# Graph layers: neighbour product before the gather, and the order of the weight splits around it

**Profile.** One profiled execution on the slowest core, in us unless ns is written; L12 is line 12 of the kernel. 1 busy time (PEld: TensorE's weight loads), 2 busy tenths in 40 slices (PEclk: granted clock), 3 DMA queues, 4 the chain that ended last, 5 costly groups with the idle time before them and its releaser, 6 DMA issues.

```text
span 1931.7 us, 28984 instructions
## 1 busy us (share of the span) xinstructions
PE 1889.8 (98%) x8737; PEld 1526.6 (79%) x8737; DVE 1572.8 (81%) x2062; ACT 598.2 (31%) x700; POOL 729.1 (38%) x331
## 2 busy tenths in 40 slices
PE   6999989999999999999999999999999999999999
PEld 6887777777777777777777777777777777777777
DVE  6665778988888888888888888888888888888886
ACT  5242236232322323232322322323222323232321
POOL 1125444433333333333333333333333333333330
PEclk8999989999999999999999999999999999999999
DMA  4121211222222222222222222222222222222211
GB/s 149 44 58 36 82 44 55 99 82 81 81 82 83 80 87 87 77 86 87 87 87 87 79 84 78 85 78 85 87 84 79 87 87 87 87 86 77 84 57 49
DMA packets 46925, 153.46 MB, mean 79 GB/s; under 512 B 5504, under 2 KB 5629, under 8 KB 46516
## 3 DMA queue, kind: packets, MB, share of 16 engines
q1 hardware_dynamic: 46900, 153.13, 24.1%
HBM read 151.83 MB, written 1.28 MB: 79 GB/s over the span
## 4 chain that ended last, share of the span: by engine, by line
PE 93%; DVE 3%; ACT 1%; DMA 1%; issue 1%; POOL 1%; DVEq 0%; SPq 0%; ACTq 0%
PE psum L1413 30%; PE psum L1412 29%; PE psum L1414 29%; PE psum L1471 2%; PE psum L1626 2%; DMA xm<-x 1%; PE psum L1434 1%; POOL w_lo L593 0%; DVE h L1273 0%; DVE h L1276 0%; DVE bn L1014 0%; DVE h L1024 0%; DVE h L1262 0%; DVE work L1279 0%; DVE h L1330 0%
## 5 line engine op out<-in xcount | busy, mean ns | idle before, releaser
L1360 DVE SCALAR_TENSOR_TENSOR h<-psum,attn,h 125x512 f32<-125x512 f32 x819 | 606.1, 747 | 226.6 <-PE psum L1414 219.5
L1412 PE MATMUL psum<-w_hi,r_hi 128*125 128x512 f32 x1606 | 635.6, 396 | 5.5 <-DVE h L1360 2.8
L1413 PE MATMUL psum<-w_hi,r_lo 128*125 128x512 f32 x1606 | 637.4, 397 | 0.0
L1414 PE MATMUL psum<-w_lo,r_hi 128*125 128x512 f32 x1606 | 636.0, 396 | 0.0
L670 POOL TENSOR_TENSOR t_all<-raw 128x1024 f32<-128x1024 f32 x126 | 305.1, 2421 | 786.6 <-DVE unit_lo L989 664.4
L1412 PEld LDWEIGHTS psum<-w_hi,r_hi 128*125 128x125 f32 x1606 | 299.5, 187 | 84.3 <-DVE h L1360 3.7
L1413 PEld LDWEIGHTS psum<-w_hi,r_lo 128*125 128x125 f32 x1606 | 298.8, 186 | 74.9
L1414 PEld LDWEIGHTS psum<-w_lo,r_hi 128*125 128x125 f32 x1606 | 298.4, 186 | 74.8
L1413 PE MATMUL psum<-unit_hi,r_lo 128*125 128x512 f32 x882 | 347.6, 394 | 0.0
L1412 PE MATMUL psum<-unit_hi,r_hi 128*125 128x512 f32 x882 | 347.2, 394 | 0.0
L1414 PE MATMUL psum<-unit_lo,r_hi 128*125 128x512 f32 x882 | 345.9, 392 | 0.0
(11 more groups left out here) (204 smaller groups left out, 1246.4 us busy)
## 6 DMA issues: line engine op xcount, KB each, us to landing
raw<-L_ffn_value_weight SPq DMA_DIRECT2D x252, 512.0 KB, 3.7
raw<-L_mix_w_qkv SPq DMA_DIRECT2D x3, 1024.0 KB, 9.2
raw<-L_gnn_Wr_t SPq DMA_DIRECT2D x3, 1024.0 KB, 12.8
raw<-L_gnn_Wl_t SPq DMA_DIRECT2D x3, 1024.0 KB, 6.9
raw<-L_ffn_value_weight SPq DMA_DIRECT2D x2, 1024.0 KB, 4.7
xm<-x SPq DMA_DIRECT2D x1, 1250.0 KB
h<-x SPq DMA_DIRECT2D x1, 1120.0 KB
out<-xm SPq DMA_DIRECT2D x5, 224.0 KB
```

Of the source, the lines that this page charges most:

```text
L1360: dve.scalar_tensor_tensor(out=h[:, t, :], in0=bank_at(PAIR_BANK[name])[0:TP, :], scalar=weight(p, kind, t), in1=h[:, t, :], op0=ALU.mult, ...
L1412: pe.matmul(dest, lhs[0], rhs[0], start=start, stop=False, **more)
L1413: pe.matmul(dest, lhs[1], rhs[0], start=False, stop=False, **more)
L1414: return pe.matmul(dest, lhs[0], rhs[1], start=False, stop=stop, **more)
```

**Starting point.**

| | before |
|---|---|
| median of 3 runs | 1935.49 us (1931.99 to 1935.77) |
| profiled execution | 1933.75 us, span 1931.7 us |
| PE busy | 1889.8 us (98%) |
| DVE busy | 1572.8 us (81%) |
| POOL busy | 729.1 us (38%) |
| ACT busy | 598.2 us (31%) |
| chain that ended last | PE 93%, DVE 3%, ACT 1%, DMA 1% |

**Computes.**

```python
xn = layernorm(x)                                  # x: 625 x 512
h, residual = xn, 0                                # graph part, 3 layers
for Wl, bl, Wr, g, b in params:                    # weights 512 x 512
    s   = segment_sum(h[src], dst, 625)            # 10,625 edges
    agg = s / maximum(count(dst), 1)
    h   = residual + agg @ Wl.T + bl + h @ Wr.T
    h   = residual = prelu(layernorm(h) * g + b, a)
x  = x + h + attention_mix(xn)                     # linear attention, 8 heads
x2 = layernorm(x)                                  # expert part, 128 experts
attn = softmax(scales / (|x2 - positions| + 0.1))
x  = x + einsum('btn,btd,nde->bte', attn, x2, value_weight) @ out_W.T + out_b
```

**Change tried.** The order of the two products of a layer is turned: `pL = h @ Wl` first, split like any other result, and then `adj` gathers the rows of `pL` straight into the layer's output banks, not transposed. The split of `h` itself and the split of the sums are gone. `Wl` now comes ahead of `Wr` in the order of stages, a third split slot is added in a tile that the layers leave free, and the splits, loads and steps are put in another order.

```diff
-    def stage_r(l):
-        return 4 + 2 * l
     def stage_l(l):
-        return 5 + 2 * l
+        return 4 + 2 * l
+    def stage_r(l):
+        return 5 + 2 * l
+    def w_slot(s):
+        return s % 2 if s < 4 or s == stage_out else (s - 4) % 3
...
-    graph_jobs = [("zR", 0, i) for i in range(T)]
+    graph_jobs = [(name, 0, i) for i in range(T) for name in ("pL", "zR")]
...
-    take(graph_jobs, (6, 7))
+    take(graph_jobs, (5, 6, 7))
...
-    LAYER_STEPS = [("add", 0), ("stats", 0), ("add", 1), ("stats", 1), ("norm", 0), ("add", 2), ("norm", 1),
-                   ("add", 3), ("add", 4), ("hT", 0), ("stats", 2), ("hT", 1), ("stats", 3), ("norm", 2),
-                   ("zR", 0), ("stats", 4), ("norm", 3), ("zR", 1), ("hT", 2), ("norm", 4), ("zR", 2),
-                   ("hT", 3), ("hT", 4)]
+    LAYER_STEPS = [("add", 0), ("stats", 0), ("norm", 0), ("add", 1), ("stats", 1), ("hT", 0), ("norm", 1),
+                   ("add", 2), ("stats", 2), ("hT", 1), ("norm", 2), ("pL", 0), ("add", 3), ("stats", 3),
+                   ("zR", 0), ("hT", 2), ("norm", 3), ("pL", 1), ("add", 4), ("stats", 4), ("zR", 1),
+                   ("hT", 3), ("norm", 4), ("pL", 2), ("zR", 2), ("hT", 4), ("pL", 3), ("zR", 3),
+                   ("pL", 4), ("zR", 4)]
...
 # SyncE: stage 5 ahead of x, stage 8 ahead of the last layer's rows
+            load_stage(5)
             sp.wait_ge(bank_full, after("qT", T - 1))
             sp.dma_start(xm, x.rearrange("(t p) n -> p t n", p=TP)).then_inc(x_again, 16)
-            for s in range(5, 8):
+            for s in range(6, 8):
                 load_stage(s)
+            load_stage(8)
             for l in range(2, LAYERS):
...
 # GpSimd
+            split_stage(stage_l(0))
             split_stage(stage_r(0))
...
+            for i in range(T):
+                mixed(i)
+            split_stage(stage_l(1))
             for l in range(1, LAYERS):
+                split_stage(stage_r(l))
                 pool.wait_ge(layer_rows_loaded[l % 2], 48 * (l // 2 + 1))
-                split_stage(stage_r(l))
-                for step, i in LAYER_STEPS:
-                    if step == "norm":
-                        h_lo(l, i)
-                    elif step == "hT":
-                        h_bias(l, i)
-                split_stage(stage_l(l))
+                for i in range(T):
+                    h_bias(l, i)
+                split_stage(stage_l(l + 1))
+            split_stage(PRE + 1)
...
 # ScalarE
-            for i in range(T - 1):
+            for i in range(T):
                 mo_rms(i)
-            act.wait_ge(bank_full, after("mo", T - 1))
-            for i in range(T):
-                h_hi(0, i)
-            mo_rms(T - 1)
-            split_stage(stage_l(0))
+            p_hi(0, 0)
+            split_stage(stage_l(1))
+            for i in range(1, T):
+                p_hi(0, i)
...
             for l in range(LAYERS):
...
+                split_stage(stage_r(l + 1))
...
-                split_stage(stage_r(l + 1))
                 for step, i in LAST_STEPS if last else LAYER_STEPS:
...
+                    elif step == "pL":
+                        p_hi(l + 1, i)
...
-                    if (step, i) == ("norm2", 2):
-                        split_stage(PRE + 1)
-                if not last:
-                    split_stage(stage_l(l + 1))
+                    if (step, i) == ("pL", 4):
+                        split_stage(stage_l(l + 2))
...
 # TensorE
+            def neighbour_job(l, i):
+                pe.wait_ge(bank_free, after("hT", l, i))
+                tile_product(start_job(("pL", l, i))[0:TP, :], h_c, i, weights(stage_l(l))).then_inc(bank_full, 1)
+            def gather(i, part_adj, part_p, j, start=False, stop=False):
+                return pe.matmul(layer_bank(i)[0:TP, :], adj[part_adj][:, j, i * TW:i * TW + TP],
+                                 p_r[part_p][:, j, :], start=start, stop=stop, skip_group_check=True)
...
-            for i in range(T):
-                sum_source(0, i)
-                if i == 0:
-                    root_job(0, 2)
+            for i in range(1, T):
+                neighbour_job(0, i)
+                root_job(0, i)
             for l in range(LAYERS):
-                root_job(l, 3)
-                root_job(l, 4)
...
+                for i in range(T):
+                    gather(i, 0, 0, 0, start=True)
...
+                    gather_tile(0)
+                    gather_tile(1)
+                    gather_tile(2)
                     turn(0)
-                    layer_tile(T - 1)
+                    gather_tile(3)
+                    gather_tile(4)
                     turn(1)
+                    pe.wait_ge(stage_split, stage_l(l + 1) + 1)
+                    neighbour_job(l + 1, 0)
                     pe.wait_ge(stage_split, stage_r(l + 1) + 1)
...
                     root_job(l + 1, 0)
+                    for i in range(1, T):
+                        if i + 1 < T:
+                            turn(i + 1)
+                        neighbour_job(l + 1, i)
+                        root_job(l + 1, i)
```

More of the change, by code:

```diff
@@ L52, in gps_kernel, with stage_l @@
     stage_k, stage_v, stage_q, stage_o = range(4)
+    def stage_l(l):
+        return 4 + 2 * l
     def stage_r(l):
-        return 4 + 2 * l
-    def stage_l(l):
         return 5 + 2 * l
+    def w_slot(s):
+        return s % 2 if s < 4 or s == stage_out else (s - 4) % 3
     PRE = 4 + 2 * LAYERS
@@ L140, in gps_kernel @@
     take(mix, [(n + 3) % BANKS for n in range(BANKS)])
-    graph_jobs = [("zR", 0, i) for i in range(T)]
+    graph_jobs = [(name, 0, i) for i in range(T) for name in ("pL", "zR")]
     for l in range(1, LAYERS):
-        graph_jobs += [("hT", l, 0), ("hT", l, 1), ("zR", l, 0), ("zR", l, 1), ("hT", l, 2), ("zR", l, 2),
-                       ("hT", l, 3), ("hT", l, 4), ("zR", l, 3), ("zR", l, 4)]
-    graph_jobs += [("x2T", i) for i in range(T)] + [("d", 1)]
-    take(graph_jobs, (6, 7))
+        graph_jobs += [("hT", l, 0), ("hT", l, 1), ("pL", l, 0), ("zR", l, 0), ("hT", l, 2), ("pL", l, 1),
+                       ("zR", l, 1), ("hT", l, 3), ("pL", l, 2), ("zR", l, 2), ("hT", l, 4), ("pL", l, 3),
+                       ("zR", l, 3), ("pL", l, 4), ("zR", l, 4)]
+    take(graph_jobs, (5, 6, 7))
+    take([("x2T", i) for i in range(T)] + [("d", 1)], (6, 7))
     JOB = {name: n for n, name in enumerate(JOBS)}
@@ L152, in after @@
         return JOB[name] + 1
-    SPLIT = [n for n in JOBS if n[0] in ("xrT", "v", "kN", "qT", "cw", "hT", "x2T")]
+    SPLIT = [n for n in JOBS if n[0] in ("xrT", "v", "kN", "qT", "cw", "hT", "pL", "x2T")]
     def hi_after(*name):
         return SPLIT.index(name) + 1
-    SUMS = [((0,), slice(0, SA)), ((1,), slice(0, SA)), ((0, 1), slice(SA, TT)),
-            ((2,), slice(0, SA)), ((3,), slice(0, SA)), ((2, 3), slice(SA, TT))]
-    LAYER_STEPS = [("add", 0), ("stats", 0), ("add", 1), ("stats", 1), ("norm", 0), ("add", 2), ("norm", 1),
-                   ("add", 3), ("add", 4), ("hT", 0), ("stats", 2), ("hT", 1), ("stats", 3), ("norm", 2),
-                   ("zR", 0), ("stats", 4), ("norm", 3), ("zR", 1), ("hT", 2), ("norm", 4), ("zR", 2),
-                   ("hT", 3), ("hT", 4)]
+    LAYER_STEPS = [("add", 0), ("stats", 0), ("norm", 0), ("add", 1), ("stats", 1), ("hT", 0), ("norm", 1),
[3 more added lines that the diff above has]
+                   ("pL", 4), ("zR", 4)]
     LAST_STEPS = [("add", 0), ("stats", 0), ("add", 1), ("stats", 1), ("norm", 0), ("add", 2), ("norm", 1),
@@ L249, in rows @@
             return [a[0:TP, :].rearrange("p (t n) -> p t n", t=T) for a in R[n]]
-        xr_c, s_c, x2_c = cols(0), cols(0), cols(0)
-        kn_r, q_c, h_r = rows(1), cols(1), rows(1)
+        xr_c, x2_c = cols(0), cols(0)
+        kn_r, q_c, p_r = rows(1), cols(1), rows(1)
         cw = [a[:, 0:J * D].rearrange("p (j n) -> p j n", j=J) for a in R[0]]
         acc_c = cols(1)
-        def sum_part(a, n):
-            chunks, at = SUMS[n]
-            return a[:, chunks[0]:chunks[-1] + 1, at]
         split_w = [[sb(f"w{n}_{part}", [128, K, D], F32R) for part in ("hi", "lo")] for n in range(2)]
+        split_w.append([a[:, 0:K * D].rearrange("p (k n) -> p k n", k=K) for a in R[0]])
         layer_rows = sb("layer_rows", [TP, 2, 3, D])
@@ L318, in gps_kernel @@
         s_hl = [a[:, 0:NS].rearrange("p (s k a n) -> p s k a n", s=4, k=HALF, a=2) for a in R[1]]
-        pos_hl = [a[:, NS:NS + K * EXPERTS].rearrange("p (k n) -> p k n", k=K) for a in R[1]]
+        pos_hl = [R[2][1][:, 3 * BW + n * BW:4 * BW + n * BW].rearrange("p (k n) -> p k n", k=K) for n in range(2)]
         psum = ctx.enter_context(nc.psum_tensor("psum", [128, BANKS * BW], F32))
@@ L353, in degree_psum @@
             return psum[0:TP, first:first + 2]
[L356 to L361, removed]
         layer_bank = bank_at
@@ L410, in gps_kernel @@
         cnt_max_ready = sem("cnt_max_ready")
-        sums_full = sem("sums_full")
-        sums_hi = sem("sums_hi")
```

(114 more changed lines are left out.)

14 lines of the change are left out of this document (removed).

**Predicted.** TensorE was taken to set the pace in the three graph layers, with short waits on VectorE. Terms -1.0 - 1.5 + 1.8 + 0.7 = 0.0 us gave no change, 1935 us, range 1928 to 1941.

**After the run.** The kernel needs nearly the same time, 0.28% more.

The change made the kernel slower: 1939.08 us (median of 13 runs) against 1932.97 us, a ratio of 1.0028 with a 95% interval of 1.002 to 1.0036. That is 5.4 us more by the ratio. The profiled execution after took 1940.17 us.

What follows compares the result with a forecast made beforehand.

Steps and rivals of the forecast that it cites:

- That TensorE's work stays the same: Graph layers: matmul work does not change; 50 gather matmuls, 11.75 us, replace old sums of 11.7 us; only order moves.
- First boundary, 1.5 us less: First layer boundary: tile 0's normalisation straight behind its statistics, about 44 us in all, 1.5 us less.
- Second boundary, 1.8 us more: Second layer boundary: GpSimd's two back-to-back weight splits hold VectorE's normalisation of tile 0, adding 1.8 us.
- The collision: Second boundary's and last layer's gather starts: two GpSimd splits, some 9.2 us, against tile 0's normalisation; 1.8 and 2 us more.
- Last layer, 0.7 us net: Last layer: 2 us more from back-to-back splits, less a later hold of 1.3 us that goes away; net 0.7 us more.
- Layer 0 earlier by 1 us: Layer 0: no wait for the high parts of h, so the first finished layer tile comes about 1 us earlier.
- The named way to slower: Both later stages: split pairs delay every normalisation, 4.6 us each, ending at 1942 us; slower by over 0.2% had chance 0.24.

**Why the prediction was wrong.**

The forecast was no change, 1935 us; the measured median is 1939.08 us, 5.4 us slower by the ratio.

**The main cause is that the new order leaves TensorE without work while VectorE makes the first two tiles of the new h; GpSimd's back-to-back weight splits make the same gap longer.** A layer boundary is the stretch from the first layer add (VectorE's step on a finished output tile) of one layer to that of the next. With the low parts of four weight splits cut from 128x2048 to 128x16 in both kernels, the old order took 43.04 and 43.03 us per boundary and the new one 44.83 and 44.82, so the order costs 3.6 us. The splits held VectorE in both kernels. Cut short, they gave the old kernel 3.9 us back by the trace (135.31 to 131.37 us from the first layer add to the last distances) and the changed kernel 6.5 us (142.36 to 135.84), so the change adds 2.6 us of hold. The rest is 1.5 us at the tail (from the last normalised tile to the last distances of the expert part), in a stretch that ran at half clock, and 0.7 us less in the last layer. 3.6 + 2.6 + 1.5 - 0.7 = 7.0, the 7.05 us by which the profiled executions differ there.

- **That TensorE's work stays the same: right.** 50 gather matmuls of 0.23 us replace sums of 11.7 us, and with VectorE's chain shortened by the PReLU of two tiles a boundary took 42.3 us, less than the old one.
- **First boundary, 1.5 us less: wrong, this is the step that failed.** It became 1.76 us longer, 44.85 against 43.09 us. The forecast took the old length, 45.60 us with about 3 us to save, from one window (188.60 to 234.20 us) that takes in the GpSimd hold of the second boundary: with the split cut short that boundary took 43.03 us. In the first boundary of the old order TensorE had only 0.75 us idle, so hardly anything could be won. This old length is about 2.5 us of the miss; the other 0.85 us is the new length, 44.85 us where about 44 was forecast. The new order opened a gap. The first tile's chain on VectorE, from layer add to new h, runs from 175.35 to 179.95 us, 4.6 us. After the first finished tile TensorE has two gather tiles of nine matmuls each, about 4.2 us, ahead of its first turn (the transposes of that tile's new h), where the old order had three layer tiles of twelve, about 8.4 us. It waited 0.63 us at the first turn and 1.07 us at the second. The second wait has a cause of its own: VectorE's chain for the second tile took 5.97 us, since the low part of tile 0's turned h now stands ahead of that tile's normalisation, and with VectorE's wait of 0.84 us for ScalarE it put the normalisation off by 1.43 us (181.56 to 182.99). An estimate from these numbers is that VectorE's old sequence there would take the second wait away, as 1.43 us is more than 1.07. No run changed VectorE's sequence alone or set the first turn a gather tile later, so how much of the 3.6 us lies in the order of the products itself stays open.
- **Second boundary, 1.8 us more: right in kind, too small.** It was 3.17 us. The collision came as foretold: L1231, the first step of a tile's normalisation, took 4.39 us instead of 0.75, held by the second of two splits until that ended at about 225.8 us. Shortening the splits brought 48.74 us to 44.82, so the hold there costs 3.9 us; the old kernel's costs 2.5. The collision is thus worth 1.4 us net, and the other 1.8 us are the new order, as in the first boundary. With the two splits of the last layer's `Wr` and the second expert moved to other places, and all work kept, the kernel took 1935.48 us, 1.0008 of the kernel before.
- **What lets one engine hold the other.** Under a running GpSimd split the layer add L1220, which reads PSUM and one SBUF tile, kept its 0.75 us at 220.20, while L1231, with two inputs in SBUF, did not end until 0.55 us after the split did (226.32 against 225.77). The Trainium skill, page "SBUF — State Buffer", section "Who interferes with whom", has that rule: a VectorE instruction with two SBUF inputs contends with a GpSimd one that reads SBUF, with at most one input and outside the two-port modes it does not, and the loser blocks for the whole instruction. This trace agrees, with 0.75 us against 4.39 us.
- **Last layer, 0.7 us net: right in size.** It was 0.58 us: 2.57 us of holds on the first tile (41.17 us, and 38.60 with the splits cut short), less 1.33 us at the tail, where a normalisation of 1.88 us took 0.55, and less 0.65 us that the new order saves there at equal splits (38.60 against 39.25).
- **Not foreseen: 1.5 us ahead of the last distances.** The granted clock was 0.61 from 312 to 316 us, so TensorE spent most of that stretch at the lower of its two levels, 1.2 GHz, and matmuls of 512 columns followed each other after 0.43 us instead of 0.23. TensorE had waited 1.98 us shortly before. With filler matmuls in the waits the granted clock was 1.00 and the stage took 6.04 us instead of 7.60. But it also took 6.08 us in the new order with the two splits moved, and 6.04 us with the PReLU of two tiles left out, both without filler. So the price of the half clock there is 1.5 us, but it is not shown that the change always pays it. The same filler in the second boundary kept the clock at 1.00 and won 0.26 us only, since VectorE set the pace there.
- **Layer 0 earlier by 1 us: not shown.** The add came 0.38 us earlier in the profile, less than the 2 us by which it varies among runs of the same code.
- **The named way to slower, both pairs of splits delaying every normalisation and 1942 us, had the right collision.** It left out the order, the larger part: 3.6 us, against 2.6 us of added hold.

**What to carry to other kernels.**

Before a sum takes a stage's length as the baseline, read every instance of that stage: here one boundary of 45.6 us hid a hold of 2.5 us that the other, at 43.1 us, did not have. When a reordering keeps the matmul count, add up what TensorE can still run between a tile's end and the next thing that needs that tile, and set it against the other engine's chain for one tile. Look in that chain for a step that itself waits for a third engine, like the 0.84 us here. Keep long GpSimd operations out of the stretch where VectorE works alone on the chain with two SBUF operands; where the place is forced, one that TensorE can cover costs less.

**What the runs showed beside that.**

The softmax's tail has two outcomes in kernels that are the same there. In the profile after, GpSimd's first weight difference (L639) started 0.07 us ahead of VectorE's two splits and ran through; timeline of GpSimd and VectorE:

```profile
328.22 2.40 POOL L639 TENSOR_TENSOR t_all<-raw 128x1024 f32<-128x1024 f32 x1 [14.77 <-DVE r_lo L948]
...
328.29 6.76 DVE L948 TENSOR_TENSOR w_lo<-raw,w_hi 128x1024 fp32r<-128x1024 f32 x2
```

In the kernel with the moved splits GpSimd's instruction, shown as starting 0.05 us ahead, took 3.52 us instead of 2.40, and VectorE's two took 4.55 us instead of 6.76:

```profile
323.06 3.52 POOL L644 TENSOR_TENSOR t_all<-raw 128x1024 f32<-128x1024 f32 x1 [13.25 <-DVE r_lo L953]
...
323.11 4.55 DVE L953 TENSOR_TENSOR w_lo<-raw,w_hi 128x1024 fp32r<-128x1024 f32 x2
```

The stretch from the last distances to the first pair product is then 21.14 us instead of 23.54. Both lengths occur, one in each profile: about 23.5 us in those of the kernels before and after, of the old order with short splits and of the run without two tiles' PReLU, and about 21.1 us in those with short splits, with moved splits and with filler. Kernels in the new order show both, the two profiles of the old order only the longer. These 2.4 us are therefore not put down to the change, and the stages were compared up to the distances only; profiled spans can differ from the timed medians by as much.

The half clock at the tail comes and goes as well. The stage ahead of the last distances took 7.6 us in the changed kernel and in its copy with short splits, and 6.04 to 6.08 us with the moved splits, with filler alone, in the old order, and with the PReLU left out. Where the stage is short without filler the clock fell too, but earlier: with the moved splits it was 0.59 from 301 to 305 us, ahead of the last normalised tile, and TensorE then still waited 0.52 us for VectorE. What decides where it falls was not tried.
